# A three-layer graph network on one core: the third high part moves between two copies, and the first item's set-up is reordered

## The chip, the cores and the metric

The kernel runs on one core of a Trainium2 chip. The time is device microseconds of one execution. The engines named below are PE (TensorE), DVE (VectorE), ACT (ScalarE), POOL (GpSimd) and SP, which only issues transfers.

## What is computed

For 32 graphs of 512 nodes with 256 features each, the kernel computes `x + gnn(relu(layernorm(x)), adj)`, where `gnn` is three rounds of

```python
A = (adj != 0)
for i in range(3):
    m = h @ weight[i]                       # 256 x 256
    aggr = A.T @ m                          # 512 x 512 mask
    r, z = sigmoid(...), sigmoid(...)       # of aggr @ w_ih.T + b_ih and h @ w_hh.T + b_hh
    n = tanh(i_n + r * h_n)
    h = (1 - z) * n + z * h
```

`weight[i] @ w_ih.T` is multiplied out once at the start, so a round is one product with the mask and one with the gate weights. Every product is made of float16 pairs: a number is split into a high part (float16) and a low part (the rest), and three matrix multiplications (high x high, high x low, low x high) stand for one.

## The kernel before, in words

**Items.** The work is a list of 96 items. A pair p (0 to 15) holds two graphs (m = 0, 1); item q = 0 to 5 of a pair is layer q // 2 of graph q % 2. The two graphs alternate, so that while PE works on one graph's item, the other engines finish the state of the other. The text calls the items of a pair first to sixth. Pair 0 starts with its own `first_item`; pairs 1 to 14 are a loop on ACT, DVE and POOL; PE's program is unrolled.

**One item on PE.** 16 products with the mask (lines 1357, 1359), and then the gate products by a scheme of seven block products (lines 1310, 1312, 1313) in place of eight: PE computes M1 into `a_ps` / `an_ps`, M5 into `p_ps` / `pn_ps`, ACT copies M1 to `b_ps` / `bn_ps` (`copy_m1` L652, `copy_m1n` L657) and M5 to SBUF (`copy_m5` L662, `copy_m5n` L667), PE adds further products on top, and DVE forms shared sums (`shared_sum` L1017, `shared_sum_n` L1023, `corner_sum` L1028). The third block from the end on PE, called S3 here, waits for `shared_sum` and for the third sum's low part; the last block, A22, waits for `corner_sum` and for the fourth sum's low part.

**Sums and their parts.** DVE makes four sums T1, T2, T4, T3 of the mask product (L920), ACT makes the high part of each (`ta_high`, L607), POOL the low part (`ta_low`, L480). POOL's order in an item is T1, th24 (L492), T2, T3, the low part of the state (`state_lo`, L474), T4, th13 (L486), and in some items further work (`ln_lo` L516, `fin_sum` L522, `rstd` L462).

**The state on DVE.** `weigh` is L973 and L985, `renew` is L995, each 1024 elements wide with two inputs in SBUF; in the sixth item and in the first item of a pair `sum_h0` (L966) stands between L973 and L985 and waits for a transposing transfer. `renew` gives `hT`; ACT makes its high part (`state_hi`, L602), POOL its low part (L474), SP transposes both for the next mask product. In second and fourth items DVE also adds an epsilon (L857, 4 elements), in third and fifth items it makes a scale and an offset (L860, L866).

**ACT in an item of the loop**, as far as the change touches it: `copy_m1`, `copy_m1n`, `copy_m5`, `ta_high(T4)`, `copy_m5n`, `ta_high(T3)`, then `ln_hi` in fifth and sixth items, then `state_hi`.

**The start.** PE multiplies 12 products of weights and ACT copies them (`copy_product`); DVE finds the largest weight and makes four scales from it; DVE, ACT and POOL then make the block sums `form` / `formh` (k = 0 to 3) and the raw blocks, each as sum, high part and low part. The second graph's layer normalisation (`first_statistics(1)`, `first_mean(1)` on DVE; `rstd`, `ln_lo`, then `sum_first(1)` on POOL; `ln_center`, `ln_hi` on ACT) is done inside the first item. SP then transposes its parts.

Of the kernel before, what the change touches and what calls it, by code (L numbers as in the profile page):

```python
# [43 lines left out]
def gnn_kernel(nc, x, adj, w_t, wih_t, whh_t, bih, bhh, out):  # L44
# [4 lines left out]
    DC = D // P  # L49
# [13 lines left out]
    with ctx:  # L63
# [384 lines left out]
        def _(pool):  # L448
# [76 lines left out]
            def first_item():  # L525
                ta_low(0, 0, T1)
                th24_low(0, 0)
                ta_low(0, 0, T2)
                rstd(0, 1)
                formh_low(2)  # L530
                form_low(2)
                ta_low(0, 0, T3)
                formh_low(3)
                form_low(3)
                ln_lo(0, 1)
                ta_low(0, 0, T4)
                sum_first(1)
                th13_low(0, 1)
# [30 lines left out]
            ln_lo(0, 0)  # L569
            formh_low(0)  # L570
            sum_first(0)
            form_low(0)
            formh_low(1)
            th13_low(0, 0)
            form_low(1)
# [8 lines left out]
        def _(act):  # L584
# [84 lines left out]
            def gates_second(p, q, last, weights=0, forms=0):  # L669
# [6 lines left out]
                if weights:  # L676
                    act.wait_ge(wx_scaled, 2)
                    raw_high_top(weights)
                    raw_high_last(weights)
# [4 lines left out]
                if weights:  # L684
                    z_gate(c22_sb, 1, 1)
                    z_gate(a_ps, 0, 0)
                if not last:
# [10 lines left out]
            def first_item():  # L698
                agg_high_first(0, 0)
                th13_high(0, 0)  # L700
                agg_high_second(0, 0)
                th24_high(0, 0)
                ta_high(0, 0, T1)
# [3 lines left out]
                copy_m1n(0, 0)  # L707
                formh_high(2)
                form_high(2)
                rawh_high_last()  # L710
                raw_high_last(0)
                copy_m5(0, 0)
                copy_m5n(0, 0)
                ta_high(0, 0, T3)
                ln_center(0, 1)
                formh_high(3)
                form_high(3)
                ta_high(0, 0, T4)
                ln_hi(0, 1)
                act.activation(prod_sb[:, 1, :, :], prod_sb[:, 1, :, :], ACT.Copy,  # L720
                               scale=wx_scale[:, 0:1]).then_inc(wx_scaled, 1)
# [5 lines left out]
            def item(p, q, first, last):  # L727
# [15 lines left out]
                copy_m1(p, q)  # L743
                copy_m1n(p, q)
# [3 lines left out]
                ta_high(p, q, T3)  # L748
# [26 lines left out]

            def raw_high_top(l):

                for d in range(DC):
                    act.activation(wx_hi[:, l, d, :, :], raw_top(prod_sb[:, l, :, :], d),
                                   ACT.Copy).then_inc(raw_hi_ready, 1)  # L780
# [6 lines left out]
            def rawh_high_top():  # L787

                for d in range(DC):
                    act.activation(wh_hi[:, d, :, :], raw_top(whh_sb[:, :, :], d),  # L790
                                   ACT.Copy).then_inc(rawh_hi_ready, 1)
# [35 lines left out]
            rawh_high_top()  # L827
            formh_high(0)
            for n in range(8, 10):
                copy_product(n)  # L830
            act.wait_ge(wx_scaled, 1)
            raw_high_top(0)
            form_high(0)
            formh_high(1)
            for n in range(10, WPRODS):
                copy_product(n)
            form_high(1)
# [9 lines left out]
        def _(dve):  # L847
# [187 lines left out]
            def first_item():  # L1035
                first_statistics(1)
                first_mean(1)
                for k in (2, 3):
                    make_formh(k)
                    if k == 2:  # L1040
                        dve.wait_ge(prod_ready, WPRODS)
                    make_form(0, k)
                rawh_low_last()
                raw_low_last(0)
                ln_offset(0, 1)
# [102 lines left out]

            def raw_low_top(l):

                for d in range(DC):
                    dve.wait_ge(raw_hi_ready, 3 * l + d + 1)
                    dve.tensor_tensor(wx_lo[:, l, d, :, :], raw_top(prod_sb[:, l, :, :], d), wx_hi[:, l, d, :, :],
                                      ALU.subtract).then_inc(raw_lo_ready, 1)
# [360 lines left out]
```

## Time and profile before

| what | value |
|---|---|
| median of 3 runs | 1781.35 us (1777.10 to 1781.72) |
| the profiled execution | 1778.91 us, span 1777.1 us |
| PE busy | 1691.8 us (95%) |
| DVE busy | 1545.1 us (87%) |
| ACT busy | 1273.5 us (72%) |
| POOL busy | 960.0 us (54%) |
| PE clock granted | 9 of 10 tenths or more in nearly every slice (mean 0.994) |

An engine's busy time is the sum of its records; PE's are pipelined, so a PE busy all the time is one that never waited. Times in rows are microseconds from the start of the span.

### The profile page before, as it was taken

Reading aid. Unit: us, or ns where it says so; the run is one execution under the profiler, and the core shown is the slowest. Engines: PE = TensorE matmul, PEld = TensorE weight load, DVE = VectorE, ACT = ScalarE, POOL = GpSimd, SP = SyncE. Lnnn points to the kernel's source line nnn. Section 1 sums busy time; section 2 is a strip of 40 time slices with the busy share of each in tenths; the row PEclk is TensorE's granted clock in tenths of the full one; section 3 lists DMA queues with packets and bytes.
Section 4 is the critical chain, followed back from the end, with each engine's and each line's share of the span. In section 5 each row is a group of like instructions: output and inputs, shape, how many; then the busy total and the mean of one; then the engine's idle time right before and its main releaser. Section 6 shows DMA issues by size and latency. Waiting matters only on the chain.

```text
span 1777.1 us, 37304 instructions
## 1 busy us (share of the span) xinstructions
PE 1691.8 (95%) x13739; PEld 1342.9 (76%) x13739; DVE 1545.1 (87%) x2831; ACT 1273.5 (72%) x2502; POOL 960.0 (54%) x790
## 2 busy tenths in 40 slices
PE   8789999999999999999999999999999999999997
PEld 5577877877777777777878777777777878777775
DVE  7798988889888898988889898888988989898877
ACT  5677776777768676777777768676777777768674
POOL 4555555465555555556465555555555455655543
PEclk9999999999999999999999999999999999999998
DMA  4324343433333433433343333433433343433231
GB/s 148 84 63 87 90 89 90 93 98 83 72 96 96 96 84 68 111 83 96 87 104 82 73 96 96 96 84 65 114 78 102 84 106 73 84 91 74 45 78 48
DMA packets 337869, 154.79 MB, mean 87 GB/s; under 512 B 270672, under 2 KB 321104, under 8 KB 337744
## 3 DMA queue, kind: packets, MB, share of 16 engines
q1 hardware_dynamic: 337744, 152.88, 36.1%
q8 instruction: 109, 1.79, 0.4%
q14 instruction: 16, 0.13, 0.0%
HBM read 69.47 MB, written 16.78 MB: 49 GB/s over the span
## 4 chain that ended last, share of the span: by engine, by line
PE 54%; issue 14%; POOL 12%; DVE 9%; ACT 8%; DMA 2%; SPq 0%; POOLq 0%; DVEq 0%; ACTq 0%
PE agg_ps L1357 6%; PE agg_ps L1359 6%; POOL hT_lo L474 4%; POOL ta_lo L480 4%; PE b_ps L1310 4%; PE b_ps L1313 4%; PE b_ps L1312 4%; PE a_ps L1310 3%; PE a_ps L1313 3%; PE a_ps L1312 3%; PE p_ps L1313 3%; PE p_ps L1310 3%; PE p_ps L1312 3%; POOL nat_lo L516 3%; PE bn_ps L1312 2%
## 5 line engine op out<-in xcount | busy, mean ns | idle before, releaser
L480 POOL TENSOR_TENSOR ta_lo<-ta_sb,ta_hi 128x256 f16<-128x256 f32 x384 | 317.0, 826 | 365.0 <-ACT ta_hi L607 364.1
L1357 PE MATMUL agg_ps<-mask,nat_hi 128*128 128x512 f16 x768 | 291.2, 379 | 2.9 <-DMA nat_lo<-hT_lo 2.9
L1359 PE MATMUL agg_ps<-mask,nat_lo 128*128 128x512 f16 x768 | 291.1, 379 | 0.0
L474 POOL TENSOR_TENSOR hT_lo<-hT,hT_hi 128x1024 f16<-128x1024 f32 x95 | 202.5, 2131 | 156.2 <-ACT hT_hi L602 156.2
L486 POOL TENSOR_TENSOR th_lo<-th_sb,th_hi 128x512 f16<-128x512 f32 x96 | 118.6, 1235 | 255.5 <-ACT th_hi L612 255.5
L1310 PE MATMUL b_ps<-th_hi,wh_hi 128*128 128x256 f16 x576 | 157.3, 273 | 48.0 <-POOL ta_lo L480 40.3
L602 ACT ACTIVATE hT_hi<-hT 128x1024 f16<-128x1024 f32 x95 | 100.5, 1058 | 129.9 <-DVE hT L995 129.9
L631 ACT ACTIVATE n_sb<-n_sb,bih_sb,gate_unscale 128x512 f32<-128x512 f32 (+1 forms) x193 | 155.8, 808 | 26.2 <-DVE n_sb L960 25.5
L621 ACT ACTIVATE r_sb<-stage,bsum,gate_unscale 128x256 f32<-128x256 f32 x96 | 57.4, 598 | 156.0 <-DVE stage L1028 156.0
L920 DVE SCALAR_TENSOR_TENSOR ta_sb<-agg_ps,c_sb 128x256 f32<-128x256 f32 x192 | 80.4, 419 | 99.4 <-ACT agg_hi L640 97.7
L607 ACT ACTIVATE ta_hi<-ta_sb 128x256 f16<-128x256 f32 x384 | 159.8, 416 | 6.7 <-DVE ta_sb L920 6.0
L1313 PE MATMUL b_ps<-th_hi,wh_lo 128*128 128x256 f16 x576 | 157.3, 273 | 0.0
L1312 PE MATMUL b_ps<-th_lo,wh_hi 128*128 128x256 f16 x576 | 157.2, 273 | 0.0
L1312 PE MATMUL b_ps<-ta_lo,wx_hi 128*128 128x256 f16 x576 | 157.0, 273 | 0.0
L1310 PE MATMUL b_ps<-ta_hi,wx_hi 128*128 128x256 f16 x576 | 157.0, 273 | 0.0
L1313 PE MATMUL b_ps<-ta_hi,wx_lo 128*128 128x256 f16 x576 | 157.0, 273 | 0.0
L1357 PEld LDWEIGHTS agg_ps<-mask,nat_hi 128*128 128x128 f16 x768 | 75.1, 98 | 84.5 <-DMA nat_lo<-hT_lo 4.0
L1359 PEld LDWEIGHTS agg_ps<-mask,nat_lo 128*128 128x128 f16 x768 | 75.1, 98 | 80.5 <-issue 0.2
L985 DVE TENSOR_TENSOR r_sb<-z_sb,r_sb 128x1024 f32<-128x1024 f32 x95 | 122.9, 1294 | 8.7
L995 DVE SCALAR_TENSOR_TENSOR hT<-n_sb,r_sb 128x1024 f32<-128x1024 f32 x95 | 116.7, 1228 | 3.4
L1310 PE MATMUL a_ps<-agg_hi,wx_hi 128*128 128x256 f16 x384 | 105.2, 274 | 9.2 <-DVE agg_lo L947 7.7
L492 POOL TENSOR_TENSOR th_lo<-th_sb,th_hi 128x512 f16<-128x512 f32 x96 | 111.3, 1159 | 0.0
(237 smaller groups left out, 6057.3 us busy)
## 6 DMA issues: line engine op xcount, KB each, us to landing
adj_in<-adj SPq DMA_DIRECT2D x32, 1024.0 KB, 7.9
x_in<-x SPq DMA_DIRECT2D x32, 512.0 KB, 4.1
x_out<-x SPq DMA_DIRECT2D x32, 512.0 KB, 4.9
out<-x_out SPq DMA_DIRECT2D x31, 512.0 KB, 3.2
nat_hi<-hT_hi SPq DMA_TRANSPOSE x64, 3.1
nat_lo<-hT_lo SPq DMA_TRANSPOSE x64, 3.1
stage<-w_t SPq DMA_DIRECT2D x3, 256.0 KB, 5.7
stage<-wih_t SPq DMA_DIRECT2D x2, 384.0 KB, 4.3
```

Of the source, the lines that this page charges most:

```text
L474: pool.tensor_tensor(hT_lo[m][(l + 1) % 2][:, :, :], hT[m][:, :, :], hT_hi[m][(l + 1) % 2][:, :, :], ALU.subtract).then_inc(h_lo_ready, 1)
L480: pool.tensor_tensor(ta_lo[:, k, :], ta_sb[:, k, :], ta_hi[:, k, :], ALU.subtract).then_inc(ta_lo_ready[k], 1)
L486: pool.tensor_tensor(th_lo[:, 0:2, :], th_sb[:, 0:2, :], th_hi[:, 0:2, :], ALU.subtract).then_inc(th13_lo_ready, 1)
L607: act.activation(ta_hi[:, k, :], ta_sb[:, k, :], ACT.Copy).then_inc(ta_hi_ready[k], 1)
L631: act.activation(n_sb[:, j, part], pre_sb[:, j, part], ACT.Tanh, bias=bih_sb[:, 2 * DC + j:2 * DC + j + 1], scale=gate_unscale[:, 0:1]).th ...
L985: dve.tensor_tensor(dif_sb[:, :, :], z_sb[:, :, :], dif_sb[:, :, :], ALU.mult).then_inc(zdif_ready, 1)
L995: dve.scalar_tensor_tensor(out=hT[m][:, :, :], in0=n_sb[:, :, :], scalar=H_SCALE, in1=dif_sb[:, :, :], op0=ALU.mult, op1=ALU.subtract).the ...
L1310: pe.matmul(dst[:, s, :], w_hi[:, g, :], x_hi, start=start and s == slots[0], stop=False, skip_group_check=True)
L1312: pe.matmul(dst[:, s, :], w_hi[:, g, :], x_lo, start=False, stop=False, skip_group_check=True)
L1313: last = pe.matmul(dst[:, s, :], w_lo[:, g, :], x_hi, start=False, stop=True, skip_group_check=True)
L1357: pe.matmul(agg_ps[:, j, :], nat_hi[m][:, j, c, :], mask[m][:, c, :], start=c == 0, stop=False)
L1359: mm = pe.matmul(agg_ps[:, j, :], nat_lo[m][:, j, c, :], mask[m][:, c, :], start=False, stop=c == SC - 1)
```

## The change

It moves instructions between places in the queues; no arithmetic of the result changes. In the loop there is one move (ACT's third high part, from behind `copy_m5n` to behind `copy_m1`). The rest is in the start and in the first item, and in the second gates of the first item. Helpers that handled both top blocks at once (`rawh_high_top`, `rawh_low_top`) are cut to one block each, so that PE's first waits can be for one block.

```diff
# POOL, first_item
                 ta_low(0, 0, T1)
+                formh_low(1)
                 th24_low(0, 0)
+                form_low(1)
                 ta_low(0, 0, T2)
-                rstd(0, 1)
                 formh_low(2)
                 form_low(2)
                 ta_low(0, 0, T3)
+                ln_lo(0, 1)
                 formh_low(3)
                 form_low(3)
-                ln_lo(0, 1)
                 ta_low(0, 0, T4)
...
# POOL, start
             ln_lo(0, 0)
+            rstd(0, 1)
             formh_low(0)
             sum_first(0)
             form_low(0)
-            formh_low(1)
             th13_low(0, 0)
-            form_low(1)
...
# ACT, gates_second
                 r_gate(p_ps, 0, 1)
-                if weights:
-                    act.wait_ge(wx_scaled, 2)
-                    raw_high_top(weights)
-                    raw_high_last(weights)
...
                 if weights:
                     z_gate(c22_sb, 1, 1)
                     z_gate(a_ps, 0, 0)
+                    act.activation(prod_sb[:, 1, :, :], prod_sb[:, 1, :, :], ACT.Copy,
+                                   scale=wx_scale[:, 0:1]).then_inc(wx_scaled, 1)
+                    act.wait_ge(wx_scaled, 2)
+                    raw_high_top(weights)
+                    raw_high_last(weights)
...
# ACT, first_item
                 agg_high_first(0, 0)
+                formh_high(1)
+                raw_high(0, 1)
                 th13_high(0, 0)
                 agg_high_second(0, 0)
+                ta_high(0, 0, T1)
+                form_high(1)
+                ln_center(0, 1)
                 th24_high(0, 0)
-                ta_high(0, 0, T1)
                 ta_high(0, 0, T2)
                 act.wait_ge(b_covered, 2)
                 copy_m1(0, 0)
                 copy_m1n(0, 0)
+                ln_hi(0, 1)
                 formh_high(2)
                 form_high(2)
+                ta_high(0, 0, T3)
+                copy_m5(0, 0)
+                copy_m5n(0, 0)
+                formh_high(3)
+                form_high(3)
                 rawh_high_last()
                 raw_high_last(0)
-                copy_m5(0, 0)
-                copy_m5n(0, 0)
-                ta_high(0, 0, T3)
-                ln_center(0, 1)
-                formh_high(3)
-                form_high(3)
                 ta_high(0, 0, T4)
-                ln_hi(0, 1)
-                act.activation(prod_sb[:, 1, :, :], prod_sb[:, 1, :, :], ACT.Copy,
-                               scale=wx_scale[:, 0:1]).then_inc(wx_scaled, 1)
...
# ACT, item (the loop)
                 copy_m1(p, q)
+                ta_high(p, q, T3)
                 copy_m1n(p, q)
                 copy_m5(p, q)
                 ta_high(p, q, T4)
                 copy_m5n(p, q)
-                ta_high(p, q, T3)
...
# ACT, start
-            rawh_high_top()
-            formh_high(0)
+            rawh_high(0)
             for n in range(8, 10):
                 copy_product(n)
+            formh_high(0)
             act.wait_ge(wx_scaled, 1)
-            raw_high_top(0)
+            raw_high(0, 0)
             form_high(0)
-            formh_high(1)
             for n in range(10, WPRODS):
                 copy_product(n)
-            form_high(1)
+            rawh_high(1)
...
# DVE, first_item
-                first_statistics(1)
-                first_mean(1)
-                for k in (2, 3):
-                    make_formh(k)
-                    if k == 2:
-                        dve.wait_ge(prod_ready, WPRODS)
-                    make_form(0, k)
+                make_formh(2)
+                dve.wait_ge(prod_ready, WPRODS)
+                make_form(0, 2)
+                make_formh(3)
+                make_form(0, 3)
                 rawh_low_last()
                 raw_low_last(0)
-                ln_offset(0, 1)
...
# DVE, start (after the four scales)
+            first_statistics(1)
+            first_mean(1)
...
             make_form(0, 0)
+            rawh_low(0)
+            ln_offset(0, 1)
+            raw_low(0, 0)
             make_formh(1)
+            ta1_sum(0, 0)
+            low_agg(0, 0, 0)
+            th13_sum(0, 0, True)
             dve.wait_ge(prod_ready, 2 * PER_LAYER)
             make_form(0, 1)
-            rawh_low_top()
-            ta1_sum(0, 0)
-            low_agg(0, 0, 0)
-            raw_low_top(0)
-            th13_sum(0, 0, True)
+            rawh_low(1)
             ta2_sum(0, 0)
             low_agg(0, 0, 1)
             th2_sum(0, 0, True)
             th4_sum(0, 0, True)
+            ta3_sum(0, 0)
             ta4_sum(0, 0)
-            ta3_sum(0, 0)
+            raw_low(0, 1)
...
# PE, first item
-                    pe.wait_ge(rawh_lo_ready, 2)
+                    pe.wait_ge(rawh_lo_ready, 1)
...
-                    pe.wait_ge(raw_lo_ready, 2)
+                    pe.wait_ge(raw_lo_ready, 1)
...
                     pe.wait_ge(m1_copied, 1)
+                    pe.wait_ge(rawh_lo_ready, 2)
...
                 pe.wait_ge(agg_lo_ready, halves(p, q, 1))
+                if start:
+                    pe.wait_ge(raw_lo_ready, 2)
```

## Rows read from the trace of the kernel before

**Rows 1.** Waits of PE in the whole span: us in total, times, longest.

```profile
PE b_ps L1310 <- POOL ta_lo L480: 40.3, 31, 1.6
```

**Rows 2.** Windows: fourth item and sixth item of pair 8 (length, busy PE, PEld, DVE, ACT, POOL).

```profile
959.20:976.40 17.20, 17.20 (x145) 13.89 (x143) 16.77 (x36) 13.83 (x29) 7.74 (x8) 1.00 0.41 98
993.60:1012.80 19.20, 17.50 (x144) 13.64 (x142) 17.34 (x31) 14.53 (x29) 12.66 (x9) 1.00 0.39 83
```

**Rows 3.** Timeline of ACT and POOL in the second item of pair 9.

```profile
1037.15 0.58 ACT L652 ACTIVATE b_ps<-a_ps 128x512 f32<-128x512 f32 x1 [0.30 <-PE a_ps L1313]
1038.40 0.58 ACT L657 ACTIVATE bn_ps<-an_ps 128x512 f32<-128x512 f32 x1 [0.67 <-PE an_ps L1313]
...
1040.15 0.43 ACT L607 ACTIVATE ta_hi<-ta_sb 128x256 f16<-128x256 f32 x1
...
1040.66 0.82 POOL L480 TENSOR_TENSOR ta_lo<-ta_sb,ta_hi 128x256 f16<-128x256 f32 x1 [3.51 <-ACT ta_hi L607]
```

**Rows 4.** Timeline of DVE in the same item.

```profile
1037.03 1.21 DVE L973 SCALAR_TENSOR_TENSOR r_sb<-n_sb,prod_sb 128x1024 f32<-128x1024 f32 x1
1038.37 1.23 DVE L985 TENSOR_TENSOR r_sb<-z_sb,r_sb 128x1024 f32<-128x1024 f32 x1
```

**Rows 5.** Timeline of DVE and POOL in the third item of pair 8.

```profile
947.89 1.47 DVE L973 SCALAR_TENSOR_TENSOR r_sb<-n_sb,prod_sb 128x1024 f32<-128x1024 f32 x1
...
949.49 1.48 DVE L985 TENSOR_TENSOR r_sb<-z_sb,r_sb 128x1024 f32<-128x1024 f32 x1
951.00 1.23 DVE L995 SCALAR_TENSOR_TENSOR hT<-n_sb,r_sb 128x1024 f32<-128x1024 f32 x1
...
948.24 1.65 POOL L480 TENSOR_TENSOR ta_lo<-ta_sb,ta_hi 128x256 f16<-128x256 f32 x1
```

**Rows 6.** Timeline of DVE and POOL in the sixth item of pair 14.

```profile
1644.91 1.23 DVE L966 TENSOR_TENSOR prod_sb<-hT_hi,hT_lo 128x1024 f32<-128x1024 f16 x1 [0.96 <-DMA hT_lo<-nat_lo]
1646.06 1.70 DVE L985 TENSOR_TENSOR r_sb<-z_sb,r_sb 128x1024 f32<-128x1024 f32 x1
...
1645.57 1.10 POOL L480 TENSOR_TENSOR ta_lo<-ta_sb,ta_hi 128x256 f16<-128x256 f32 x1 [1.09 <-ACT ta_hi L607]
```

**Rows 7.** Timeline of DVE and POOL in the sixth item of pair 8.

```profile
1002.01 1.30 DVE L966 TENSOR_TENSOR prod_sb<-hT_hi,hT_lo 128x1024 f32<-128x1024 f16 x1 [0.31 <-DMA hT_lo<-nat_lo]
1003.24 1.21 DVE L985 TENSOR_TENSOR r_sb<-z_sb,r_sb 128x1024 f32<-128x1024 f32 x1
...
1000.58 1.65 POOL L480 TENSOR_TENSOR ta_lo<-ta_sb,ta_hi 128x256 f16<-128x256 f32 x1
1003.34 1.64 POOL L480 TENSOR_TENSOR ta_lo<-ta_sb,ta_hi 128x256 f16<-128x256 f32 x1 [1.10 <-ACT ta_hi L607]
```

**Rows 8.** Timeline of PE, POOL and DVE in the fourth item of pair 8: S3, A22, and before them.

```profile
970.47 0.27 PE L1310 MATMUL b_ps<-th_hi,wh_hi 128*128 128x256 f16 x1
974.40 0.27 PE L1310 MATMUL b_ps<-th_hi,wh_hi 128*128 128x256 f16 x1
...
969.38 0.69 DVE L1017 TENSOR_TENSOR p_ps<-b_ps,stage 128x512 f32<-128x512 f32 x1
971.58 1.20 DVE L857 TENSOR_SCALAR ln_ve<-ln_mv 128x4 f32<-128x4 f32 x1
973.54 0.68 DVE L1028 TENSOR_TENSOR stage<-b_ps,stage 128x512 f32<-128x512 f32 x1
...
970.62 2.13 POOL L474 TENSOR_TENSOR hT_lo<-hT,hT_hi 128x1024 f16<-128x1024 f32 x1 [0.64 <-ACT hT_hi L602]
```

**Rows 9.** Timeline of the first two items: POOL, DVE and PE.

```profile
46.69 2.13 POOL L516 TENSOR_TENSOR nat_lo<-ln_y,nat_hi 128x1024 f16<-128x1024 f32 x1
53.80 2.12 POOL L468 TENSOR_TENSOR hT<-hT_hi,hT_lo 128x1024 f32<-128x1024 f16 x1 [4.35 <-DMA hT_lo<-nat_lo]
...
61.35 0.42 DVE L920 SCALAR_TENSOR_TENSOR ta_sb<-agg_ps,c_sb 128x256 f32<-128x256 f32 x1
...
63.01 0.39 PE L1310 MATMUL a_ps<-agg_hi,wx_hi 128*128 128x256 f16 x1 [3.07 <-DVE agg_lo L947]
```

More of the change, by code:

```diff
@@ L774, in pair, with raw_high @@
                     item(p, q, first, last)
+            def raw_high(l, d):
+                act.activation(wx_hi[:, l, d, :, :], raw_top(prod_sb[:, l, :, :], d),
+                               ACT.Copy).then_inc(raw_hi_ready, 1)
             def raw_high_top(l):
                 for d in range(DC):
-                    act.activation(wx_hi[:, l, d, :, :], raw_top(prod_sb[:, l, :, :], d),
-                                   ACT.Copy).then_inc(raw_hi_ready, 1)
+                    raw_high(l, d)
             def raw_high_last(l):
@@ L785, in raw_high_last, with rawh_high @@
                                ACT.Copy).then_inc(raw_hi_ready, 1)
[L787 to L791, printed above, removed]
+            def rawh_high(d):
+                act.activation(wh_hi[:, d, :, :], raw_top(whh_sb[:, :, :], d),
+                               ACT.Copy).then_inc(rawh_hi_ready, 1)
             def rawh_high_last():
@@ L1147, in pair, with raw_low @@
                     item(p, q, first, last)
+            def raw_low(l, d):
+                dve.wait_ge(raw_hi_ready, 3 * l + d + 1)
+                dve.tensor_tensor(wx_lo[:, l, d, :, :], raw_top(prod_sb[:, l, :, :], d), wx_hi[:, l, d, :, :],
+                                  ALU.subtract).then_inc(raw_lo_ready, 1)
             def raw_low_top(l):
                 for d in range(DC):
-                    dve.wait_ge(raw_hi_ready, 3 * l + d + 1)
-                    dve.tensor_tensor(wx_lo[:, l, d, :, :], raw_top(prod_sb[:, l, :, :], d), wx_hi[:, l, d, :, :],
-                                      ALU.subtract).then_inc(raw_lo_ready, 1)
+                    raw_low(l, d)
             def raw_low_last(l):
@@ L1160, in raw_low_last, with rawh_low @@
                                   ALU.subtract).then_inc(raw_lo_ready, 1)
-            def rawh_low_top():
-                for d in range(DC):
-                    dve.wait_ge(rawh_hi_ready, d + 1)
-                    dve.tensor_tensor(wh_lo[:, d, :, :], raw_top(whh_sb[:, :, :], d), wh_hi[:, d, :, :],
-                                      ALU.subtract).then_inc(rawh_lo_ready, 1)
+            def rawh_low(d):
+                dve.wait_ge(rawh_hi_ready, d + 1)
+                dve.tensor_tensor(wh_lo[:, d, :, :], raw_top(whh_sb[:, :, :], d), wh_hi[:, d, :, :],
+                                  ALU.subtract).then_inc(rawh_lo_ready, 1)
             def rawh_low_last():
```

## The prediction

> **What bounds the kernel now.** I read three views in this order: who waited for whom on PE, the busy time by item, and then the timeline of all engines in single items. In the loop PE is the bound of four items in six. The fourth item of pair 8 is 17.2 us long and PE is busy for all of it, while DVE is busy 16.8 us beside it [rows 2]. The sixth item is 19.2 us with 17.5 us of PE work [rows 2]. The missing time there is the one large wait of PE in the kernel, for the low part of a sum on POOL: 40.3 us in 31 waits, that is the first and sixth items of most pairs [rows 1]. The sum in question is T4, whose low part stands behind the state's low part on POOL, and that stands behind the new state on DVE. So a loop item is governed by two things: PE's own work, and the time at which DVE finishes the state (L973, L985, L995). Anything that delays this chain costs its full amount in the sixth item and is hidden in the others, until their slack is used up. The slack can be read in the fourth item: S3 starts at 970.47, and its shared sum was done at 969.38 + 0.69 = 970.07; A22 starts at 974.40, and its corner sum was done at 973.54 + 0.68 = 974.22 [rows 8]. So 0.4 and 0.18 us, of which about 0.04 is the hop between engines. In the start, the second graph is late: its low part is made at 46.69, its transposed form is summed only at 53.80, and PE gets its first aggregate low part at 63.01, after a wait of 3.07 us [rows 9].
>
> **The loop: where the third part lands.** ACT now runs T3's high part between two copies. There is room: behind `copy_m1` ACT idles 0.67 us until PE is ready for `copy_m1n` [rows 3], and one such part takes 0.43 us, so no copy is later. ACT's sequence ends 0.31 us earlier. PE wants T3's low part only at S3, well after it is there already, so an earlier low part saves nothing by itself. In the second item of pair 9, T3's high part would start a copy's length (0.58 us, less the 0.08 by which records of one engine overlap) behind 1037.15, so at 1037.65, and POOL starts 0.51 us behind that (1040.15 to 1040.66 now) [rows 3], at 1038.16 in place of 1040.66.
>
> That is where it lands beside DVE. L973 ends at 1038.24 and L985 starts at 1038.37 [rows 4]. Both have two inputs in SBUF, and the trace shows that such an instruction and a POOL low part don't run together. In rows 5 the low part asked at 948.24 while L973 ran, and ended at 949.89; a free one takes 0.67 us, so it began at 949.22, 0.14 before L973's recorded end. L985 then took 1.48 us in place of 1.23: it was held 0.25 us. In rows 6 the same thing happens between L966 and L985, which follow each other without a gap: L985 took 1.70 us in place of 1.21 [rows 6, 7], so 0.49 us more. Today's T3 mostly escapes this: in rows 7 it asks at 1003.34, sits out L985 (1.64 us), and runs beside L1017, which reads PSUM. The move takes it from this harmless place to a costly one.
>
> *Second item:* POOL finds the way free at 1038.16, runs to 1038.83, and L985 can start at about 1038.69 in place of 1038.37: the state is 0.3 us later. PE doesn't feel it (the corner sum had 0.5 us there). But what follows is rigid: even L857, four elements, takes 1.20 us because it sits out the state's low part [rows 8], so the shift is handed on to the next item's first sums.
> *Third item:* 0.3 carried over, and T3's low part, now behind T2's, gets in between L985 and L995, whose gap is only 951.00 - 950.97 = 0.03 [rows 5], so 0.35 more. The shared sum is then 0.25 us too late for S3.
> *Fourth item:* 0.4 still carried against PE, 0.25 more from L973 to L985. Against the slack above (0.4 and 0.18) PE loses about 0.15 at the first aggregate product, 0.1 at S3 and 0.25 at A22: 0.5 us.
> *Fifth item:* ACT has slack of its own again, and since its sequence is 0.31 us shorter, the state's high part starts some 0.1 us earlier. Gain 0.1, handed to the sixth.
> *Sixth item:* L966 starts at 1002.01 behind its transfer, held a moment by T2's low part (1000.58 + 1.65 = 1002.23) [rows 7]. T3's low part follows T2's, sits out L966 and gets in before L985, as in rows 6. The state is 0.49 us later, less the 0.1: +0.38. In 10 of the 14 pairs of the loop L966 starts that early. In 3, of which rows 6 show one, its transfer lands 0.6 to 1.0 us later and L985 already pays the 0.49; there T3's low part is finished before L966, and the item gains 0.6. In one pair +0.3.
> *First item:* L985 is delayed by 0.49 too, but DVE now idles 0.5 us for PE behind it: 0. In two pairs with a late transfer it gains 0.5.
>
> Sum of the loop, pairs 1 to 14: third and fourth items 0.25 + 0.5 = 0.75, in about 13 pairs, 9.7; sixth items 10 x 0.38 - 3 x 0.6 + 0.3 = 2.3; first items -1.0. Together +11.0. Bounds: without the carry from item to item the fourth item alone loses 0.1, and the loop costs 2.7; nothing at all, if the part slips in without touching DVE, is the low end; the high end, with every low part holding DVE for its whole 0.67 us, is about 15. I take 11, since the hand-over is rigid in every item I compared.
> The Trainium skill says in "SBUF — State Buffer", section "SBUF: two separate sides", that the port pair of DVE and GpSimd is an exclusive lock held for the whole instruction, against a DVE instruction with two SBUF inputs. Rows 5 and 6 agree on the exclusion, but show 0.25 to 0.49 us rather than a whole 0.67; by the page's wording the loop would cost the 15.
>
> **The start.** It is built from the durations now on each engine, with the same exclusion. The second graph's statistics fall under the first graph's low part on POOL, where DVE's scaling waits for POOL in any case: 0.15 us. The raw and form blocks in smaller portions bring, by my working, PE's first weight product some 1.7 us forward and M5's second half some 4 us. Then it stalls: on DVE `rawh_low_last` and `raw_low_last` stand ahead of the shared sum, ACT makes their high parts only at about 39.2 to 39.6, and POOL's `ln_lo` (2.13 us [rows 9]) now falls on them. The shared sum ends at about 43.0, as it does now. Behind it POOL has less queued, and the second item starts some 2.5 us earlier, at about 49. The larger gain follows: the second graph's low part is done at about 42 in place of 46.69 + 2.13 = 48.8, its transposed sum at about 48 in place of 55.9. DVE then waits for ACT, which has to scale the second layer's products (1.56 us) and make three raw parts ahead of th13 and tanh. DVE's first sum of the second item comes at about 53.8 in place of 61.35, and PE's first aggregate low part at about 55.4 in place of 63.01 [rows 9]: 7.6 us. Bounds: 2.5, if only the start of the second item moves and the rest is found to be held by ACT; 9.5, if `raw_low_last` gets in ahead of `ln_lo`. I take 7.6. From there pair 0 is bound by DVE, so that the delays of the loop's kind hit PE directly: +1.4 for its five items. What is moved past a queue: SP gets the second graph's two transposing transfers earlier, with nothing ahead of them; its loads follow as before.
>
> **Sum.** -7.6 + 1.4 + 11.0 = +4.8 on the profiled execution's 1778.91 us (span 1777.1): 1783.7. The median of the runs shown, 1781.35, lies 2.4 above that execution; I add a third of it: 1784.5. A difference under 0.3% (5.3 us) can hardly be told from none here.
>
> **Rivals.**
> (a) *The exclusion doesn't bite in the loop*: T3's low part meets no DVE instruction, because it starts a tenth earlier or later than I place it. For: the second items meet a gap of 0.13 us, so little decides. Against: the sixth item has L966 and L985 without a gap. Then -7.6 + 0.4 = 1771.7 and with the median's share 1772.5: faster.
> (b) *The hand-over is softer*: it is absorbed by ACT between items. Loop 2.7: -7.6 + 1.4 + 2.7 = 1775.4, with the share 1776.5.
> (c) *Slower: the start gives back its gain.* Place: ACT's row of work ahead of the second item's th13 and of tanh, and POOL's `ln_lo` in front of the last form parts. If the gain at PE's first aggregate product of the second item is under about 5 us, the loop's 11 decides. At 2.5 us of gain: -2.5 + 1.4 + 11 = +9.9, so 1789. For: PE then idles over 4 us ahead of S3, and whatever of ACT's row comes later than I place it delays everything behind. Against: all its inputs are ready by then in my working.
> (d) *Exclusion for the whole instruction*, the skill's wording: 1788.
>
> **How the numbers follow.** The forecast 0.45 (own range 1779 to 1789), (a) 0.2, (b) 0.1, (c) 0.15, (d) 0.1. Range: 1773 to 1792, which leaves out half of (a) and the ends of (c). Faster by over 5.3 us (below 1776): (a), part of (b): 0.24. Slower (above 1786.7): (c), (d) and a fifth of the forecast: 0.35. The same: 0.41.
>
> **What would show it.** In the profile after: L985 in sixth items at 1.70 us in most pairs (now 1.21), and in second items about 0.3 longer; T3's low part starting 2.5 us earlier in second items; PE waiting for the shared sum (L1017) in third and fourth items, where it doesn't now; sixth items at 19.6 us, fourth at 17.7. In the start: `hT` of the second graph summed at 48, L1310 into `a_ps` of the second item at 55.4. If L985 keeps 1.2 us, (a) holds; if it is 1.7 but third and fourth items stay at 17.2, (b); if the second item's product comes after 58, (c).

## The result, and the profile after

The changed kernel takes 1787.90 us (median of 5 runs, 1785.15 to 1789.43) against 1781.35 us before (5 runs, 1777.10 to 1781.91): a ratio of 1.0042, 95% interval 1.0026 to 1.0057. It is slower by 0.4%, just beyond the 0.3% named in the prediction. The span of the profiled execution is 1783.2 us, 6.1 us longer than before; the sum of the prediction was +4.8. The median of the kernel after lies 2.75 us above its profiled execution (1785.15 us), the one before 2.44.

**The loop.** The three lines of DVE's state are now L977, L989 and L999 (before L973, L985, L995). In the groups by line, the numbers behind the bar are the busy time of all in us, the mean of one in ns and the idle time before them. Kernel before:

```profile
L985 DVE TENSOR_TENSOR r_sb<-z_sb,r_sb 128x1024 f32<-128x1024 f32 x95 | 122.9, 1294 | 8.7
L995 DVE SCALAR_TENSOR_TENSOR hT<-n_sb,r_sb 128x1024 f32<-128x1024 f32 x95 | 116.7, 1228 | 3.4
```

Kernel after:

```profile
L989 DVE TENSOR_TENSOR r_sb<-z_sb,r_sb 128x1024 f32<-128x1024 f32 x95 | 140.5, 1479 | 8.6
L999 DVE SCALAR_TENSOR_TENSOR hT<-n_sb,r_sb 128x1024 f32<-128x1024 f32 x95 | 121.3, 1277 | 3.4
```

The same instruction over the same data costs DVE 17.6 us more in all (L989 against L985). Why it does is seen in the second item of pair 9. Timeline of POOL and DVE, kernel after:

```profile
1039.99 0.67 POOL L480 TENSOR_TENSOR ta_lo<-ta_sb,ta_hi 128x256 f16<-128x256 f32 x1 [0.97 <-ACT ta_hi L607]
...
1038.89 1.22 DVE L977 SCALAR_TENSOR_TENSOR r_sb<-n_sb,prod_sb 128x1024 f32<-128x1024 f32 x1
1040.24 1.50 DVE L989 TENSOR_TENSOR r_sb<-z_sb,r_sb 128x1024 f32<-128x1024 f32 x1
1041.86 1.22 DVE L999 SCALAR_TENSOR_TENSOR hT<-n_sb,r_sb 128x1024 f32<-128x1024 f32 x1
```

L977 ends at 1040.11, POOL's low part runs from 1039.99 to 1040.66, and L989, which before took 1.23 us [rows 4], is held to 1.50. The low part had 0.42 us left (1040.66 - 1040.24) when L989's record starts, and L989 is 0.27 longer. In the third item POOL goes in twice. DVE and then POOL, kernel after, third item of pair 8:

```profile
950.55 1.48 DVE L989 TENSOR_TENSOR r_sb<-z_sb,r_sb 128x1024 f32<-128x1024 f32 x1
952.06 1.58 DVE L999 SCALAR_TENSOR_TENSOR hT<-n_sb,r_sb 128x1024 f32<-128x1024 f32 x1
953.56 0.69 DVE L1021 TENSOR_TENSOR p_ps<-b_ps,stage 128x512 f32<-128x512 f32 x1
...
949.29 3.26 POOL L480 TENSOR_TENSOR ta_lo<-ta_sb,ta_hi 128x256 f16<-128x256 f32 x2
```

The row of POOL holds two low parts back to back (T2's and T3's), 3.26 us for what takes about 1.35 undisturbed (twice 0.67). The second gets in between L989 and L999, as forecast: L999 takes 1.58 in place of 1.23 [rows 5]. In the sixth item the two stand between L970 (before L966) and L989, where before L985 took 1.21 [rows 7]. In the first item of a pair it is L970 that is held: 1.72 us in the usual pair, 1.22 before. Kernel after, sixth item of pair 8:

```profile
1003.39 1.31 DVE L970 TENSOR_TENSOR prod_sb<-hT_hi,hT_lo 128x1024 f32<-128x1024 f16 x1 [0.30 <-DMA hT_lo<-nat_lo]
1004.63 1.69 DVE L989 TENSOR_TENSOR r_sb<-z_sb,r_sb 128x1024 f32<-128x1024 f32 x1
...
1001.97 3.26 POOL L480 TENSOR_TENSOR ta_lo<-ta_sb,ta_hi 128x256 f16<-128x256 f32 x2
```

PE shows it first at its weight loads (PEld), which wait for the shared sum 46 times in place of 8. Waits in the whole span (us in total, times, longest), kernel before and, in a second fence, kernel after:

```profile
PEld b_ps L1310 <- DVE p_ps L1017: 9.3, 8, 1.6
```

```profile
PEld b_ps L1319 <- DVE p_ps L1021: 25.9, 46, 5.7
```

The size of PE's loss is in the lengths of the items. Windows of the fourth and the sixth item of pair 8, kernel after (columns as in [rows 2]):

```profile
960.20:977.90 17.70, 17.65 (x144) 13.64 (x143) 17.27 (x37) 13.99 (x30) 7.75 (x7) 1.00 0.40 95
995.10:1014.70 19.60, 17.68 (x145) 13.70 (x144) 17.76 (x32) 14.47 (x29) 12.67 (x9) 1.00 0.40 82
```

The table gives the usual length of an item in pairs 1 to 14 (its start is its first product with the mask on PE) and the difference summed over the 14 pairs.

| item | before | after | sum of 14 pairs | forecast of the sum |
|---|---|---|---|---|
| first | 18.33 | 18.33 | -1.0 | -1.0 |
| second | 17.21 | 17.21 | -0.6 | 0 |
| third | 17.21 | 17.49 | +3.5 | +3.2 |
| fourth | 17.21 | 17.69 | +6.8 | +6.5 |
| fifth | 17.21 | 17.21 | -0.3 | 0 |
| sixth | 19.24 | 19.56 | +1.6 | +2.3 |
| all | | | +10.1 | +11.0 |

Single items lie in these sums beside the usual ones. In the kernel after, the third item of pair 6 (18.93) and the fourth of pair 11 (19.03) are 1.4 and 1.3 us over the usual, since the item behind each waits at its first product for a late transfer (1.28 and 1.18 us). The late pairs of the forecast came as well: the sixth items of pairs 1, 5 and 14 gained 0.49, 0.94 and 0.38 us, the first items of pairs 2 and 11 some 0.5.

**The start.** Pair 1 begins at 152.38 in place of 156.52: 4.1 us gained, where -7.6 + 1.4 = -6.2 was forecast. 1.1 us of the difference lie ahead of all that was changed in the first item: PE's first product with the mask comes at 23.79 in place of 22.69, and PE's product with the largest weight is that much later already (15.43, 14.33). Both stand behind the loads of the inputs; the runs below with the same start have the first product between 22.63 and 23.37. Counted from that first product, PE's first weight product is 1.65 us earlier than before (forecast 1.7) and M5's second half 3.55 (forecast 4). Then PE stalls ahead of S3. PE, DVE and POOL of the kernel after:

```profile
45.94 0.39 PE L1319 MATMUL b_ps<-th_hi,wh_hi 128*128 128x256 f16 x1 [5.40 <-DVE p_ps L1021]
46.13 0.42 PE L1321 MATMUL b_ps<-th_lo,wh_hi 128*128 128x256 f16 x1
...
41.64 2.45 DVE L1176 TENSOR_TENSOR wh_lo<-whh_sb,wh_hi 128x384 f16<-128x384 f32 x1 [1.44 <-ACT wh_hi L800]
44.02 1.26 DVE L1164 TENSOR_TENSOR wx_lo<-prod_sb,wx_hi 128x384 f16<-128x384 f32 x1
45.20 0.69 DVE L1021 TENSOR_TENSOR p_ps<-b_ps,stage 128x512 f32<-128x512 f32 x1
...
41.56 2.12 POOL L516 TENSOR_TENSOR nat_lo<-ln_y,nat_hi 128x1024 f16<-128x1024 f32 x1
43.64 1.22 POOL L504 TENSOR_TENSOR wh_lo<-n_sb,wh_hi 128x384 f16<-128x384 f32 x1
```

DVE's last raw block waits for its high part on ACT until 41.64, by 0.08 us too late to go ahead of POOL's `ln_lo`, sits it out, and the next raw block sits out L504. The shared sum is done at 45.9, not at 43.0. And when PE goes on, it does so at half its rate: from 46.13 on the matmuls start 0.21 us apart, and from 50.09 on 0.11. The windows of the kernel after show the clock that was granted (the third number from the end):

```profile
40.00:41.00 1.00, 0.54 (x5) 0.23 (x3) 0.20 (x1) 1.00 (x3) 1.00 (x2) 1.00 0.00 0
46.90:47.90 1.00, 1.00 (x7) 0.69 (x6) 0.85 (x1) 0.00 (x0) 1.00 (x1) 0.50 0.84 287
49.90:50.90 1.00, 1.00 (x11) 0.85 (x10) 0.90 (x2) 0.15 (x1) 0.00 (x0) 0.96 1.05 397
```

0.50 is 1.2 GHz, 1.00 is 2.4 GHz. The record of the granted clock has 0.50 from 43.16, within the wait, to 49.98. From 45.94 to 49.97 PE starts 19 matmuls at the lower of the two, each 0.10 us later than it would be, 1.96 us in all. The second graph's low part is done at 43.7 (forecast 42) and its transposed form is summed at 49.7 (forecast 48, before 55.9). The second item starts at 53.80 (before 51.52; forecast 49). Behind it ACT is the late one, as the rival (c) said: its scaling of the second layer's products starts only at 53.24, and th13's high part at 56.10. The first aggregate product of the second item in PE's timeline, kernel after:

```profile
60.21 0.28 PE L1319 MATMUL a_ps<-agg_hi,wx_hi 128*128 128x256 f16 x1 [0.97 <-DVE agg_lo L951]
```

It was at 63.01 [rows 9] and was forecast for 55.4: a gain of 2.8 us and not 7.6. The prediction had named a product after 58 as the sign of its rival (c). But the third item starts at 72.66 in place of 78.21, so 5.55 earlier. Of the other 2.75 us, 2.05 are the clock again, the other way round (20 matmuls started at 0.2 us distance from 63.01 on), and some 0.8 a wait for DVE's second shared sum that is all but gone at the item's end. Kernel before, windows behind its wait of 3.07 us, then kernel after, behind its wait of 0.97:

```profile
63.00:64.00 1.00, 0.99 (x5) 0.73 (x6) 1.00 (x3) 1.00 (x3) 1.00 (x1) 0.50 0.00 0
66.00:67.00 1.00, 1.00 (x6) 0.72 (x5) 1.00 (x1) 0.00 (x0) 0.00 (x0) 0.50 0.00 0
```

```profile
60.20:61.20 1.00, 0.99 (x9) 0.90 (x10) 1.00 (x3) 1.00 (x3) 1.00 (x1) 1.00 0.00 0
```

The kernel before ran some 4 us of the second item at 0.50, the kernel after none. Both also had a stretch at 0.50 in the first item, of 3.4 us each (36.5 to 39.9 before, 32.9 to 36.3 after). The prediction had left the clock out everywhere.

### The profile page after: what moved, and what is told of

Read it like the earlier page. It is cut to its first block, busy times and chain, and to the rows that moved or that the text cites. A ratio compares the mean times of both kernels' runs of the same rounds, so it can differ in the third digit from the quotient of the medians.

```text
span 1783.2 us, 37305 instructions
## 1 busy us (share of the span) xinstructions
PE 1698.9 (95%) x13739; PEld 1338.1 (75%) x13739; DVE 1561.6 (88%) x2831; ACT 1275.2 (72%) x2502; POOL 962.4 (54%) x790
## 4 chain that ended last, share of the span: by engine, by line
DVE 25%; PE 24%; issue 23%; POOL 18%; ACT 7%; DMA 2%; SPq 0%; DVEq 0%; POOLq 0%; ACTq 0%
POOL ta_lo L480 6%; POOL nat_lo L516 5%; POOL hT_lo L474 4%; PE agg_ps L1366 4%; PE agg_ps L1368 4%; DVE r_sb L989 3%; DVE r_sb L977 3%; DVE n_sb L958 3%; DVE ta_sb L924 2%; PE b_ps L1319 2%; POOL th_lo L492 2%; ACT r_sb L621 2%; DVE n_sb L964 2%; PE b_ps L1322 2%; PE b_ps L1321 2%
## 5 line engine op out<-in xcount | busy, mean ns | idle before, releaser
L486 POOL TENSOR_TENSOR th_lo<-th_sb,th_hi 128x512 f16<-128x512 f32 x96 | 120.1, 1251 | 258.5 <-ACT th_hi L612 258.5
L1319 PE MATMUL b_ps<-th_hi,wh_hi 128*128 128x256 f16 x576 | 157.8, 274 | 55.6 <-POOL ta_lo L480 40.8
L989 DVE TENSOR_TENSOR r_sb<-z_sb,r_sb 128x1024 f32<-128x1024 f32 x95 | 140.5, 1479 | 8.6
L999 DVE SCALAR_TENSOR_TENSOR hT<-n_sb,r_sb 128x1024 f32<-128x1024 f32 x95 | 121.3, 1277 | 3.4
L1319 PEld LDWEIGHTS b_ps<-th_hi,wh_hi 128*128 128x128 f16 x576 | 56.1, 97 | 86.3 <-DVE stage L1032 53.2
```

What stands on the lines that cost most here:

```text
L989: dve.tensor_tensor(dif_sb[:, :, :], z_sb[:, :, :], dif_sb[:, :, :], ALU.mult).then_inc(zdif_ready, 1)
L999: dve.scalar_tensor_tensor(out=hT[m][:, :, :], in0=n_sb[:, :, :], scalar=H_SCALE, in1=dif_sb[:, :, :], op0=ALU.mult, op1=ALU.subtract).the ...
L1319: pe.matmul(dst[:, s, :], w_hi[:, g, :], x_hi, start=start and s == slots[0], stop=False, skip_group_check=True)
```

## Experiments

Theories: **L** (exclusion and carry in the loop): T3's early low part delays L989 and L999, and the delay is handed on from item to item. **S** (start): the second graph and the raw blocks collide on DVE and POOL ahead of the shared sum. Their rivals: the loop's loss comes from elsewhere (the start's new phase, the late transfers), and the start's stall is ACT's. All ratios are of medians to the kernel before, run beside it, with a 95% interval; a span is that of the one profiled execution.

**One: the loop's move undone.**

```diff
                 copy_m1(p, q)
-                ta_high(p, q, T3)
                 copy_m1n(p, q)
                 copy_m5(p, q)
                 ta_high(p, q, T4)
                 copy_m5n(p, q)
+                ta_high(p, q, T3)
```

> The changed kernel with ACT's third high part back at its old place in the loop (behind copy_m5n); the start stays as changed. My theory (the loop's move costs about 10 us by DVE and POOL excluding each other, the start gains about 4): third, fourth and sixth items of pairs 1 to 14 back at 17.21, 17.2 to 17.3 and 19.24 us, span near 1773, that is 4 below the kernel before and 10 below the changed one. Rival (the loop is longer for another reason, such as transfers that land later): third and fourth items stay at 17.5 and 17.7.

Measured: 1774.35 us (before 1779.67), ratio 0.9972 (0.9963 to 0.9981); span 1772.3. The usual third and fourth items are back at 17.21, sixth at 19.24; late transfers still lengthen the third item of pair 6 (18.87) and the fourth of pair 11 (18.61). L989 in the groups by line:

```profile
L989 DVE TENSOR_TENSOR r_sb<-z_sb,r_sb 128x1024 f32<-128x1024 f32 x95 | 122.3, 1287 | 8.7
```

The rest of the change is a gain of 0.3%; the spans differ by 1783.2 - 1772.3 = 10.9 us. 9.7 of that lie in pairs 1 to 14 and are the moved line's; 0.8 are the inputs, which came that much earlier in this execution (first product at 23.02, 23.79 in the kernel after).

**Two: the loop's move alone**, on the kernel before (the same six lines, the other way).

> The kernel before with nothing but the loop's move. My theory: 10 to 11.5 us slower than before (ratio about 1.006), with third items at 17.49, fourth at 17.69, sixth at 19.56 us, and the start as before (second item from 51.5, third from 78.5). Rival (loop and start interact): under 5 us slower.

Measured: 1792.86 us, ratio 1.0080 (1.0066 to 1.0094); span 1790.1, so +13.0. Items of 17.49, 17.70 and 19.56 us, a start as before (pair 1 at 157.24). Pairs 1 to 14 take 12.2 us more than before, with three items of 18.9 to 19.1 us ahead of late transfers among them, where the kernel after has two. The usual lengths don't depend on what happens in the start; which transfers come late does.

**Three: ACT's new order, with POOL's T3 low part held until L989 has ended.**

```diff
+                pool.wait_ge(zdif_ready, items(*before(p, q)))
                 ta_low(p, q, T3)
```

> The changed kernel, ACT's order as changed, but POOL makes T3's low part only when DVE's L985 of the state update (zdif) is done. It tells the exclusion of DVE and POOL from ACT's order itself. If the low part's place beside L985 costs the time: L985 back at 1.2 us in all items and the time of the run with the old ACT order (about 10 below the changed kernel), although ACT's order is the new one. Rival (the new ACT order itself costs, since copies come later): no gain over the changed kernel.

Measured: 1776.47 us, ratio 0.9981 (0.9971 to 0.9992); span 1775.4. Sixth items fall to 18.94, below the 19.24 of before. L990 is the old L989:

```profile
1000.14 1.21 DVE L990 TENSOR_TENSOR r_sb<-z_sb,r_sb 128x1024 f32<-128x1024 f32 x1
1001.27 0.69 DVE L1022 TENSOR_TENSOR p_ps<-b_ps,stage 128x512 f32<-128x512 f32 x1
...
1001.43 0.67 POOL L480 TENSOR_TENSOR ta_lo<-ta_sb,ta_hi 128x256 f16<-128x256 f32 x1 [2.30 <-DVE r_sb L990]
```

In the sixth item the meeting is taken away and ACT's order kept, and L990 takes 1.21 again: it is the meeting of the two instructions that costs, not ACT's order. L1022, which reads PSUM, isn't held beside the same low part (0.69). In second items the hold only moves the meeting on: the low part starts when L990 has ended and holds L1000 (the old L999). Second item of pair 9 of this run:

```profile
1036.62 1.71 DVE L1000 SCALAR_TENSOR_TENSOR hT<-n_sb,r_sb 128x1024 f32<-128x1024 f32 x1
...
1036.58 0.67 POOL L480 TENSOR_TENSOR ta_lo<-ta_sb,ta_hi 128x256 f16<-128x256 f32 x1 [2.53 <-DVE r_sb L990]
```

That is 0.48 us in place of the 0.27 at L989, handed on to the third item: third items are 17.35 or, in seven of 14 pairs, 18.08, which is worse than 17.49. Why they fall in two groups is told at experiment six. So the span is 7.8 us under the kernel after, and not the 10 that were expected. Why 18.94 is under 19.24 was left open by this run.

**Four: in the first item, the shared sums ahead of the last raw blocks**, on experiment one.

```diff
-                rawh_low_last()
-                raw_low_last(0)
                 shared_sum(0, 0)
                 shared_sum_n(0, 0)
+                rawh_low_last()
+                raw_low_last(0)
```

> As the run with the old loop order, and in the first item DVE makes the shared sums (L1021, L1027) ahead of the last raw low parts instead of behind them. Theory: PE's wait of 5.4 us for the shared sum ahead of S3 goes, PE then waits for POOL's last form parts (behind ln_lo) and starts the last two blocks 3 to 4 us earlier; second item starts at about 50, and the time is 2.5 to 4 us below the run with the old loop order. Rival (the start is bound by ACT's and POOL's row, not by this wait): under 1 us.

Measured: 1772.41 us, ratio 0.9966 (0.9953 to 0.9979); span 1767.6. PE:

```profile
40.66 0.27 PE L1319 MATMUL b_ps<-th_hi,wh_hi 128*128 128x256 f16 x1 [1.16 <-POOL ta_lo L480]
...
45.16 0.27 PE L1319 MATMUL p_ps<-hT_hi,wh_hi 128*128 128x256 f16 x1 [2.37 <-POOL wx_lo L498]
```

The wait of 5.40 is 1.16, a second one of 2.37 has come behind it (the last block sum's low part on POOL, behind `ln_lo`), and pair 1 starts at 148.47 in place of 151.32. The place of the stall is shown, and about half of it was to be had: 2.85 us at pair 1. The two medians differ by 1.9 us only, less than the 2.5 to 4 expected, and their intervals overlap; the gain is read from the trace.

**Five: of the loop's move only the sixth item's, with POOL held**, on experiment four.

```diff
                 copy_m1(p, q)
+                if q == 5:
+                    ta_high(p, q, T3)
...
-                ta_high(p, q, T3)
+                if not (q == 5):
+                    ta_high(p, q, T3)
# POOL
+                if q == 5:
+                    pool.wait_ge(zdif_ready, items(*before(p, q)))
                 ta_low(p, q, T3)
```

> The kernel after with the first item's shared sums ahead of the last raw blocks (as in e4_shared_first) and, of the loop's move, only the sixth item's: there ACT makes T3's high part early, and POOL starts its low part only when L989 has ended. Theory (T3's low part costs only where it gets in between two of DVE's state instructions): sixth items at 18.94 us as in e3_pool_hold (19.24 without the move), third and fourth items at 17.21 as in e1_loop_old, L989 near 1287 ns; span 1767.6 - 10 to 14 x 0.3 = 1763.5 to 1764.5. Rival (the sixth item's gain in e3 came from its third and fourth items, which handed less on): sixth items at 19.24, span 1767.6.

Measured: 1767.58 us (before 1776.58), ratio 0.9955 (0.9942 to 0.9969); span 1765.5. Sixth items stay at 19.24 or 19.25: the theory as written fell, the rival stands. The 0.3 us of experiment three came from an earlier item.

**Six: early in second items alone**, and **seven: in fourth items alone**, each on experiment one (the edit of five with `q == 1`, `q == 3`, without the hold).

> e1_loop_old with the third high part early in second items alone. Theory (delays of the state are handed on from item to item): second item 17.21, since PE has slack there; L989 some 0.3 us longer in second items; the next items pay a part: third at 17.21, fourth 0.0 to 0.2 above 17.21. Rival (each item pays for itself alone): everything as in e1, span 1772.3. Rival (the carry is the larger part of the loss): fourth items above 17.45, span over 1775.5.

> e1_loop_old with the third high part early in fourth items alone. Theory: without a delay carried in, the fourth item alone loses about 0.1 (S3 and A22 have 0.4 and 0.18 us of slack against 0.25 to 0.3 us): 17.3, against 17.69 with the move everywhere; span 1772.3 + 14 x 0.1 = 1773.7. Rival (the fourth item's 0.48 is its own, no carry): fourth items at 17.69, span 1779.

Measured: six 1781.96 us, ratio 1.0037 (1.0024 to 1.0050), span 1778.4; seven 1776.02 us, ratio 0.9993 (0.9983 to 1.0003), span 1774.4. In seven, fourth items are 17.34 us, so +0.13 against +0.48 with the move everywhere: by itself it costs what was worked out for it, and the rest is carried in. In six, the moved item stays at 17.21 and its successors pay: fourth items 17.29 or 17.37, and third items 17.21 or, in five pairs, 17.87. So the first theory's items came, but for the five long third ones; the fourth items above 17.45 of the last rival didn't, and its span did for another reason (those five, and three items ahead of late transfers). Of the 0.35 that are carried into the fourth item, the second item's move brings 0.08 to 0.16; no run has the third item's alone. The long third items differ from the short ones by one meeting. DVE and POOL ahead of the third item, pair 9 (short) and pair 8 (long), of the same execution:

```profile
1047.45 0.42 DVE L967 TENSOR_TENSOR n_sb<-c22n_sb,n_sb 128x256 f32<-128x256 f32 x1
...
1047.41 1.48 POOL L486 TENSOR_TENSOR th_lo<-th_sb,th_hi 128x512 f16<-128x512 f32 x1 [2.98 <-ACT th_hi L612]
...
940.30 1.39 DVE L967 TENSOR_TENSOR n_sb<-c22n_sb,n_sb 128x256 f32<-128x256 f32 x1
...
940.26 1.16 POOL L486 TENSOR_TENSOR th_lo<-th_sb,th_hi 128x512 f16<-128x512 f32 x1 [2.98 <-ACT th_hi L612]
```

The recorded starts are 0.04 us apart in both, and in the ten us before the two pairs differ nowhere by more than 0.01. In pair 9 DVE has the way first and POOL takes 1.48; in pair 8 POOL has it, and DVE's quarter-size instruction takes 1.39 in place of 0.42. The third item is 0.66 longer for it. The long third items of experiment three have the same meeting (its L965, pair 9, 1.39 us from 1045.35). The kernel before has it too, in pairs 3, 9, 12 and 14, whose third items are 17.59 or 17.60; experiments one and four, with the same loop, have it in other pairs, and the kernel after and experiment nine in none. What decides it wasn't found. What it costs grows with the shift: 0.38 us unshifted, 0.66 here, 0.73 against 17.35 in experiment three.

**Eight: in the first item, POOL's last block sums ahead of `ln_lo`**, on experiment five.

```diff
-                ln_lo(0, 1)
                 formh_low(3)
                 form_low(3)
+                ln_lo(0, 1)
```

> e5_sixth_only with POOL's low parts of the last block sums (L504, L498) ahead of the second graph's low part (L516) in the first item. Theory (PE's wait of 2.37 us ahead of the last M5 block in e4 is this queue on POOL): that wait falls to 0.5 or less, the second item starts 1.5 to 2.1 us earlier (50.76 to about 49), and hT of the second graph is summed some 1 to 2 us later; pair 1 starts 0 to 1.5 us earlier than in e5, since the second item's first sums wait for ACT's row of raw parts anyhow. Rival (the second graph's state is what binds): pair 1 starts later by 1 us or more.

Measured: 1771.24 us, ratio 0.9980 (0.9971 to 0.9989); span 1768.3, 2.8 longer than five. The second item starts 2.4 us earlier (49.05, five 51.49), PE waits 1.87 for a sum on DVE in place of the 2.37, and the second graph's state is ready at 48.53 + 2.33 = 50.86 in place of 49.45. Then PE's first aggregate product and, in a second fence, the window behind it:

```profile
58.95 0.39 PE L1324 MATMUL a_ps<-agg_hi,wx_hi 128*128 128x256 f16 x1 [3.07 <-DVE agg_lo L956]
```

```profile
59.90:60.90 1.00, 1.00 (x7) 0.67 (x6) 1.00 (x3) 0.66 (x2) 0.76 (x2) 0.50 0.00 0
```

0.93 us later than in five (58.02) and now at clock 0.50 until about 62, where five had 1.00. So the third item starts 3.4 us later than in five: 0.93 at this product, 1.5 of clock, and about 1.0 at a later wait for DVE's second shared sum. Pair 1 starts at 152.08, in five at 149.23. The clock came out differently in the two, and that alone is no effect of the edit (see ten). Experiment ten has the start of five and the clock of this run (1.00 until 58, then 0.50 for 3.4 us), and its pair 1 starts at 150.31: with the clock alike the edit costs 1.8 us, so the rival holds. What PE wins ahead of a wait, it waits longer there.

**Nine: early in fifth items alone**, and **ten: in fifth and sixth items, the sixth's held**, both on experiment four (the edit of five with `q == 4`, without the hold; with `q in (4, 5)`, the hold for 5).

> e4_shared_first with the third high part early in fifth items alone. Theory (what shortened the sixth items of e3_pool_hold to 18.94 us was ACT's shorter queue in the item before, since in e5_sixth_only the sixth item's own early part gave nothing): fifth items stay at 17.21, DVE's weigh (L977) starts 0.3 us earlier in the sixth, sixth items 18.94 in most pairs, span 10 to 14 x 0.3 = 3 to 4 us under e4 and e5 (1767.6, 1765.5): about 1763. Rival (the 0.3 us came from the longer third and fourth items ahead): sixth items at 19.24, span 1765 to 1768.

> e9_fifth_only with the sixth item's third high part early too, and its low part held on POOL until L989 has ended. Theory: sixth items 18.94 as in e9, first items 18.33 as everywhere, so the same span within 1 us; rival (the sixth item's shorter ACT queue helps the first item as the fifth's helps the sixth): first items 18.0, 4 us less than e9.

Measured: nine 1764.50 us (before 1776.49), ratio 0.9934 (0.9920 to 0.9947), span 1762.0; ten 1763.40 us, ratio 0.9925 (0.9912 to 0.9939), span 1762.9. Fifth items stay at 17.21 though L992 (the old L989) is held there too:

```profile
972.03 1.50 DVE L992 TENSOR_TENSOR r_sb<-z_sb,r_sb 128x1024 f32<-128x1024 f32 x1
```

Sixth items are 19.00 (expected 18.94), first items 18.33 in both. ACT's shorter queue in the fifth item is what shortens the sixth, by 0.24 us: DVE's first `weigh` starts 6.54 us after the start of the sixth item, in the kernel before and in five 6.78 (in three 6.47, which is the 0.3 of its 18.94). The early part of the sixth item has no such heir. The two intervals overlap, so ten can't be called better than nine; both beat the kernel before and the changed one. Ten, whose start is that of four, five and nine, also shows the clock by itself: it had 1.00 from 45 to 51 us and started its second item at 49.10, then waited 2.14 at 57.29 and had 0.50 from 58.2 to 61.6. Four, five and nine had 0.50 for 3.4 us from about 46 on and 1.00 later. Four started its second item at 50.76, so 1.7 later, and had its first aggregate product at 57.28 all the same: what the clock took ahead of that wait, PE waited less. Ten paid behind the wait, and its pair 1 starts 1.8 us later than that of four (150.31, 148.47).

## Why the prediction was right, and where it wasn't

The range held the time, and the forecast's mechanism in the loop is the one that came. In the start it isn't: there the rival (c) came, by the prediction's own sign. "Within 0.3%" had the larger chance, too, and the result lies just on the slower side. The median is 3.4 us above the forecast: 1.4 in the profiled execution (2.1 by a start that gained less, 0.9 back in the loop, 0.3 in the rest), and 2.0 because the median lies 2.75 us above that execution and not 0.8. The number alone would fit the rivals as well, (d) with 1788 and (c) with 1789; what tells them apart is the trace. By steps:

- *The moved low part meets DVE's state.* Right, and shown by experiments one to three: in second items L989 takes 1.50 (forecast 0.3 longer), in third items L999 0.35 longer, in sixth items L989 1.69 (forecast 1.70). PE waits for T4's low part as before (40.8 us in all, [rows 1] 40.3), in longer items.
- *The loop's sum, +11.0.* Measured +10.1; by experiment one +9.7 and by experiment two +12.2 in pairs 1 to 14, the last with one late transfer more. Fourth items 0.48 for 0.5, third 0.28 for 0.25, sixth 0.32 for 0.38. In the sixth two terms were off and offset each other: ACT's shorter queue gives 0.24 to 0.3 and not 0.1 (experiments three and nine), and the low part takes more than the 0.49 at L989, since sixth items with it are 0.6 longer than without (19.56 against 18.94).
- *The carry.* Right (experiment seven: 0.13 without it), though the prediction had only its smooth form; that a small shift can turn a meeting of POOL and DVE round (experiment six) was not in it. In the kernel after no third item met it, in the one before four did; without that the third items' sum would be 1.5 worse, and without its one late transfer 1.4 better. That the sums of the third and the fourth items came so close is owed to that balance in part.
- *Rivals (a), (b), (d)* are out: L989 is not at 1.2 us, third and fourth items are longer, and a held instruction loses 0.27 to 0.49 us, not the whole 0.67 of a low part. What it loses is the rest of the low part at its own recorded start, less 0.12 to 0.15: 0.42 left and 0.27 lost (L989, second item), 0.49 and 0.35 (L999), 0.60 and 0.48 (L989, sixth item), 0.63 and 0.48 (L1000 in experiment three). The Trainium skill ("SBUF — State Buffer", section "SBUF: two separate sides") says that whichever starts first has the pair for the whole instruction and the other fully blocks. The trace agrees up to that 0.12 to 0.15. A late asker loses only what is left, so the 0.67 and the 15 us that the prediction drew from the page don't follow from it. The prices of the rivals are a little off in themselves: (b) adds up to 1776.2 with the median's share, not 1776.5, and (c) and (d) leave the share out.
- *The start, -7.6.* This is the step that failed, by size. Of the forecast gain at the first aggregate product 2.8 us came. The second item started at 53.8 and not at 49, and that is two terms. The shared sum was done at 45.9 and not at 43.0: 1.1 of these 2.9 us are the later inputs, the rest is put down to DVE's raw block, which came 0.08 us behind POOL's `ln_lo` (experiment four gets 2.85 us back at pair 1 by going round it). And the clock was 0.50 behind that stall (2 us). That pair 1 still gained 4.1 us is owed in part (2.05 us) to a term that the prediction lacked too, the clock of 0.50 that the kernel before had at 63 us and the changed one hadn't. Rival (c) came: it named the place (PE idle over 4 us ahead of S3, then ACT's row), the gain at that product is under its 5 us and the product itself comes after its 58, at 60.21. It named no clock, and its price of +9.9 is 3.8 over the +6.1 of the spans, mostly because pair 1 gained 4.1 us and not 2.5 - 1.4 = 1.1.
- *Pair 0, +1.4.* Items three to six together: pair 1 gained 4.1 where the third item had gained 5.55, so +1.4 as forecast. But only half of it is what the forecast put there, the delays of the loop's kind: experiment two, with the old start, has 0.75 from the third item to pair 1, and experiment one, without the loop's move, has 0.7 as well, all of it in the third item (20.77 in place of 20.10). The number is right in part by luck.

## What to carry to other kernels

An instruction moved to an idle place of its own engine still moves the one that follows it on another engine; look at what that one will run beside, and whether it shares a way with it. A cost that is hidden in its own item should be followed through the next two, since it is paid where the slack is smallest; the same move can be right in one item of a cycle (here the fifth) and worth nothing or a loss in the others. In a stretch with waits of some microseconds, read TensorE's granted clock before pricing the work behind the wait: a stall taken away in one place can lengthen the next.

## What the runs showed of the hardware beyond what was expected

- The meetings of POOL and DVE came out either way at the same 0.04 us between the recorded starts, and the loser's record grows by what is left of the winner's, less some 0.15: L967 1.39 for 0.42 (1.12 left), L486 1.48 for 1.16 (0.46 left).
- TensorE's clock stood at 0.50 behind PE's waits of 5.40 us (kernel after) and 3.07 us (kernel before, experiment eight), and 1.00 behind waits of 0.97 and 1.27 at the second item's first aggregate product. In the first item, 0.50 came behind waits of 2.17 (before) and 2.29 (after), but not behind 2.37 (experiment one). With the waits of 1.16 and 2.37 of one and the same start it came out either way, in the first item or in the second (experiments four and ten). What decides it was not tried.
- The same loop took 1500.0 us for pairs 1 to 14 in experiment one and 1498.1 in experiment four: other items end in a wait for a late transfer. In the kernel after PE waits 4.8 us in all for `nat_lo` at an item's first product. Differences of spans under 2 us are not read as effects here, unless the usual length of an item shows them.
